# The first attention's weights of three images turned by VectorE and DMAs instead of TensorE, with the values stationary and new orders on every engine

## What was changed

For images 1, 2 and 3 `turn_weights` and `read_turned` are gone. VectorE transposes a tile of exponentials within its 32x32 blocks (`transpose_blocks`), and for each pair of tiles 16 DMAs move groups of 32 partitions to their places (`move_blocks`: 16 x 64 KB a pair, 64 DMAs an image). Most are issued by SyncE, some by ScalarE. Image 0 keeps the transposes on TensorE. For all four images the operands of `attend` change places: the values are stationary, the turned weights move, so that channels lie on partitions; ScalarE copies the result out (`read_attended`) and eight TensorE transposes turn it back (`turn_attended`). `e0T` grows to eight tiles, and `hidden` and `combine_rows` now lie in it; `e1` grows from four tiles to eight. All orders are written out anew: PSUM uses go round the three slots, tiles of different images and parts are interleaved more, `down` is split by experts, and `h_lo_half` of image 2 goes from VectorE to GpSimd.

```diff
+QUADS = P // 32
+PAIRS = T // 2
+MOVES = QUADS * QUADS
+SLOTS = 3
...
+        blocks = sb("blocks", [P, 2, QUADS, 2, N // QUADS])
+        e0T = sb("e0T", [P, PAIRS * 2 * N])
+        by_quad = e0T[:, :].rearrange("p (r h a x) -> p r h a x", r=PAIRS, h=2, a=QUADS)
+        by_query = e0T[:, :].rearrange("p (t a m j) -> p t m a j", t=T, a=QUADS, m=T)
+        hidden = e0T[:, Q * N:2 * Q * N].rearrange("p (q n) -> p q n", q=Q)
+        combine_rows = e0T[:, 0:Q * N].rearrange("p (q n) -> p q n", q=Q)
...
+            def move_blocks(n, r, a):
+                pair = moved(n, r)
+                eng.wait_ge(blocks_done, 2 * pair + 2)
+                eng.wait_ge(total_filled[r // 2], SUM_PLACE["attended", n - 1] + 1)
+                if n > 2:
                     for k in range(K):
-                        eng.wait_ge(hidden_done[k], Q * n)
-                spread = scratch.rearrange("(q e t) n -> e q (t n)", e=2, q=Q)
-                for k in range(K):
-                    for h in range(2):
-                        parts = slice(h * Q // 2, (h + 1) * Q // 2)
-                        for e in range(2):
...
+            move_blocks(1, 0, 1)
+            move_blocks(1, 0, 0)
+            move_blocks(1, 0, 3)
+            move_blocks(1, 1, 0)
+            move_blocks(1, 1, 2)
+            move_blocks(1, 1, 1)
+            move_blocks(1, 2, 2)
+            move_blocks(1, 2, 3)
+            move_blocks(1, 2, 0)
+            load_image(3)
+            move_blocks(1, 3, 0)
+            move_blocks(1, 3, 3)
+            move_blocks(1, 3, 2)
             load_tokens(1)
...
             def exp0(n, t):
                 slot, before = place(n, "scores", t)
                 eng.wait_ge(max_done, n * T + t + 1)
+                if n == 0 and t > 1:
+                    turned, turns = place(0, "turned", t - 2)
+                    eng.wait_ge(slot_filled[turned], turns + 1)
+                if n == 1 and t < 2:
+                    turned, turns = place(0, "turned", T - 2 + t)
+                    eng.wait_ge(slot_filled[turned], turns + 1)
+                if (n - 1) * T + t > 1:
+                    eng.wait_ge(blocks_done, (n - 1) * T + t - 1)
                 eng.activation(e0[:, t % 2, :], whole(slot), ACT.Exp, bias=negmax[:, t:t + 1],
                                accum_out=den[:, t:t + 1]).then_inc(slot_read[slot], 1)
 
-            def read_turned(n, t):
-                slot, before = place(n, "turned", t)
+            def read_turned(t):
+                slot, before = place(0, "turned", t)
                 eng.wait_ge(slot_filled[slot], before + 1)
-                copy(e0T[:, t % 2, :], whole(slot)).then_inc(slot_read[slot], 1)
+                copy(e0T[:, t * N:(t + 1) * N], whole(slot)).then_inc(slot_read[slot], 1)
+
+            def read_attended(n, k):
+                if n > 0:
+                    slot, before = place(n - 1, "attended")
+                    eng.wait_ge(slot_filled[slot], before + 1)
+                eng.wait_ge(total_filled[k], SUM_PLACE["attended", n] + 1)
+                copy(attended[:, cols(k)], total[k][:, :]).then_inc(total_read[k], 1)
 
             def exp1(n, t):
...
+            def move_blocks(n, r, a):
+                pair = moved(n, r)
+                eng.wait_ge(blocks_done, 2 * pair + 2)
...
+            for i in range(0, 3):
+                exp0(0, i)
+            read_turned(0)
+            read_turned(1)
+            exp0(0, 3)
+            read_turned(2)
+            read_turned(3)
+            for i in range(4, 7):
+                exp0(0, i)
+            h_high(1, 0, 1)
+            read_turned(4)
+            exp0(0, 7)
+            query_hi(1)
+            read_turned(5)
+            read_turned(6)
+            read_attended(0, 0)
+            read_turned(7)
+            for i in range(0, 3):
...
             def attend(n, t):
                 k, j = divmod(t, TK)
@@ -701,13 +882,35 @@
                     eng.wait_ge(slot_read[value], values_before + 1)
                 if j == 0 and SUM_PLACE["attended", n] > 0:
                     eng.wait_ge(total_read[k], SUM_PLACE["attended", n])
-                turned, before = place(n, "turned", t)
-                eng.wait_ge(slot_read[turned], before + 1)
+                if n == 0:
+                    turned, before = place(0, "turned", t)
+                    eng.wait_ge(slot_read[turned], before + 1)
+                    exps = e0T[:, t * N:(t + 1) * N].rearrange("p (m a j) -> p m a j", m=T, a=QUADS)
+                else:
+                    pair = moved(n, t // 2)
+                    eng.wait_ge(shuffled[pair % 2], 16 * MOVES * (pair // 2 + 1))
+                    exps = by_query[:, t]
                 for m in range(T):
-                    last = eng.matmul(total[k][:, tile(j)], e0T[:, t % 2, tile(m)], values[:, m, :],
+                    last = eng.matmul(total[k][:, tile(j)].rearrange("p (a j) -> p a j", a=QUADS), values[:, m, :], exps[:, m],
                                       start=(m == 0), stop=(m == T - 1))
                 if j == TK - 1:
                     last.then_inc(total_filled[k], 1)
+
+            def turn_weights(t):
+                scored, before = place(0, "scores", t)
+                eng.wait_ge(slot_read[scored], before + 1)
+                slot = fill(0, "turned", t)
+                for m in range(T):
+                    last = eng.transpose(slots[slot][:, m // TK, tile(m % TK)], e0[:, t % 2, tile(m)], ident[:, :])
+                last.then_inc(slot_filled[slot], 1)
+
+            def turn_attended(n, k):
+                eng.wait_ge(total_read[k], SUM_PLACE["attended", n] + 1)
+                slot = fill(n, "attended")
+                for j in range(TK):
+                    t = k * TK + j
+                    last = eng.transpose(slots[slot][:, k, tile(j)], attended[:, tile(t)], ident[:, :])
+                last.then_inc(attended_turned if k == 0 else slot_filled[slot], 1)
 
             def turn_cosine(n, k):
                 eng.wait_ge(cosT_done, K * n + k + 1)
@@ -733,7 +936,7 @@
                 eng.wait_ge(e1_done, n * T + t + 1)
                 for i in range(T):
...
+            attend(1, 0)
+            scores(1, 6)
+            scores(1, 7)
+            attend(1, 1)
+            attend(1, 2)
+            turn_cosine(0, 0)
+            turn_cosine(0, 1)
+            attend(1, 3)
+            queries(2)
+            gram(0, 0)
+            attend(1, 4)
+            for i in range(0, 3):
+                scores(2, i)
+            attend(1, 5)
+            gram(0, 1)
+            scores(2, 3)
+            gram(0, 2)
+            scores(2, 4)
+            attend(1, 6)
+            gram(0, 3)
+            attend(1, 7)
+            turn_attended(1, 0)
+            scores(2, 5)
+            turn_attended(1, 1)
...
+            for i in range(5, 8):
+                context_tile(0, i)
+            queries(3)
+            for i in range(0, 4):
+                attend(2, i)
+            turn_normed2(0)
+            attend(2, 4)
+            turn_cosine(1, 0)
+            turn_cosine(1, 1)
+            route(0)
+            attend(2, 5)
+            shared(0)
+            attend(2, 6)
+            attend(2, 7)
+            turn_combine(0)
+            turn_attended(2, 0)
+            expert(0, 0, 0)
+            turn_attended(2, 1)
+            for i in range(1, 4):
+                expert(0, 0, i)
+            expert(0, 1, 0)
+            project_values(3)
+            expert(0, 1, 1)
+            expert(0, 1, 2)
...
+            def transpose_blocks(n, t):
+                slot, before = place(n, "scores", t)
+                pair, half = moved(n, t // 2), t % 2
+                eng.wait_ge(slot_read[slot], before + 1)
+                if pair > 1:
+                    eng.wait_ge(shuffled[pair % 2], 16 * MOVES * (pair // 2))
+                eng.transpose(blocks[:, pair % 2, :, half, :].rearrange("p c (m j) -> p m c j", j=32),
+                              e0[:, t % 2, :].rearrange("p (m c i) -> p m c i", c=QUADS, i=32)).then_inc(blocks_done, 1)
...
-                eng.wait_ge(total_filled[k], SUM_PLACE["attended", n] + 1)
+                slot, before = place(n, "attended")
+                if k == 0:
+                    eng.wait_ge(attended_turned, n + 1)
+                else:
+                    eng.wait_ge(slot_filled[slot], before + 1)
                 for j in range(TK):
                     t = k * TK + j
-                    last = eng.scalar_tensor_tensor(out=tokens[n % 2][:, t, :], in0=total[k][:, tile(j)],
+                    last = eng.scalar_tensor_tensor(out=tokens[n % 2][:, t, :], in0=slots[slot][:, k, tile(j)],
                                                     scalar=rden[:, t:t + 1], in1=imageT[:, t, :],
                                                     op0=ALU.mult, op1=ALU.add)
-                last.then_inc(total_read[k], 1)
+                last.then_inc(half_added if k == 0 else slot_read[slot], 1)
 
             def add_context(n, k):
...
```

(129 more changed lines are left out.)

978 lines of the change are left out of this document (596 added, 382 removed).

## What the kernel has to compute

```python
def _L0_conv_ref(x, gn_w, gn_b, qkv_w, qkv_b, proj_w, proj_b):     # group norm (32 groups) + attention
    h = _group_norm(x, gn_w, gn_b).reshape(B, C, H * W)
    qkv = jnp.einsum('oc,bcn->bon', qkv_w, h) + qkv_b[None, :, None]
    q, k, v = jnp.split(qkv, 3, axis=1)
    attn = jax.nn.softmax(jnp.einsum('bcn,bcm->bnm', q, k) * C ** -0.5, axis=-1)
    h = jnp.einsum('bcm,bnm->bcn', v, attn)
    return x + (jnp.einsum('oc,bcn->bon', proj_w, h) + proj_b[None, :, None]).reshape(x.shape)

def _L1_attn_ref(x):
    xn = x / (jnp.linalg.norm(x, axis=-1, keepdims=True) + 1e-12)
    scores = jnp.einsum('bid,bjd->bij', xn, xn)
    return jnp.einsum('bij,bjd->bid', jax.nn.softmax(scores * scores, axis=-1), x)

def _L1_ffn_ref(x, ...):                                            # 8 experts of 64, top 2, and a shared one
    shared_out = silu(x @ shared_gate) * (x @ shared_up) @ shared_down
    probs = softmax(x @ router); combine = the two largest of probs, else 0
    y = einsum('enh,ehd->end', silu(einsum('nd,edh->enh', x, W_gate)) * einsum('nd,edh->enh', x, W_up), W_down)
    return shared_out + einsum('ne,end->nd', combine, y)

x = _L0_conv_ref(x, ...)              # x: (32, 128, 32, 32) float32
t = _to_tokens(x)                     # 32 x 1024 tokens of 128
t = t + _L1_attn_ref(_ln_t(t))
t = t + _L1_ffn_ref(_ln_t(t), ...)
```

## Where the time went without the edit

| what | before |
|---|---|
| median of 3 runs | 392.61 us (392.01 to 392.61) |
| the profiled execution, its own time | 391.73 us |
| its span on the slowest core | 389.9 us, 6179 instructions |
| spans of the 8 cores | 384.4 to 389.9 us |
| granted TensorE clock, mean of each core | 0.978 to 0.996 |
| TensorE busy | 365.9 us (94%), 2461 matmuls |
| VectorE busy | 214.3 us (55%) |
| ScalarE busy | 194.6 us (50%) |
| GpSimd busy | 55.1 us (14%) |
| DMA | 16.42 MB, 16% of the 16 engines' span |
| the chain that ended last | PE 76%, DVE 10%, issue 6%, ACT 3%, POOL 2%, DMA 2% |

### Profiler output for the unedited kernel

The page is one execution under the profiler, slowest core; times in us unless marked ns, Lnnn a source line. Parts: engine busy times, 40 slices in busy tenths (PEclk is TensorE's granted clock), DMA queues, the critical chain, the costliest instruction groups (busy, mean ns, idle before and its releaser), DMA issues.

```text
span 389.9 us, 6179 instructions; the slowest of 8 cores (384.4 to 389.9 us)
## 1 busy us (share of the span) xinstructions
PE 365.9 (94%) x2461; PEld 325.9 (84%) x2461; DVE 214.3 (55%) x571; ACT 194.6 (50%) x272; POOL 55.1 (14%) x54
## 2 busy tenths in 40 slices
PE   5889998999999999898999999798999999999696
PEld 4779897899899899677999999676999899778575
DVE  2463639775914783868702763767510614986534
ACT  1456636374973646446373655345374874314220
POOL 2020005000500022025200010025000100060031
PEclk9699999999999999999999999989999999999899
DMA  3430010001100000037100000017100000080083
GB/s 88 112 89 0 18 63 31 2 10 55 45 2 0 2 0 2 1 51 219 60 0 3 0 2 0 3 39 182 54 2 2 0 2 1 19 201 27 32 164 106
DMA packets 12268, 16.42 MB, mean 42 GB/s; under 512 B 4112, under 2 KB 5584, under 8 KB 12240
## 3 DMA queue, kind: packets, MB, share of 16 engines
q1 hardware_dynamic: 11264, 15.71, 15.7%
q10 hardware_dynamic: 976, 0.33, 0.4%
HBM read 13.80 MB, written 2.23 MB: 41 GB/s over the span
## 4 chain that ended last, share of the span: by engine, by line
PE 76%; DVE 10%; issue 6%; ACT 3%; POOL 2%; DMA 2%; POOLq 0%; SPq 0%; DVEq 0%
PE total L736 15%; PE total L707 12%; PE slot L629 7%; PE slot L630 7%; PE slot L632 7%; PE slot L694 6%; PE total L792 6%; PE slot L623 3%; PE slot L625 3%; PE slot L624 3%; PE slot L678 2%; DVE negmax L965 2%; POOL hidden L386 2%; DMA image<-in_x 2%; ACT e L477 1%
## 5 line engine op out<-in xcount | busy, mean ns | idle before, releaser
L965 DVE TENSOR_REDUCE negmax<-slot 128x1 f32<-128x1024 f32 x32 | 39.1, 1220 | 51.0 <-PE slot L632 50.9
L736 PEld LDWEIGHTS total<-x,e 128*128 128x128 f32 x512 | 61.2, 192 | 2.1
L707 PE MATMUL total<-values,e0T 128*128 128x128 f32 x512 | 62.7, 276 | 0.0
L707 PEld LDWEIGHTS total<-values,e0T 128*128 128x128 f32 x512 | 61.1, 192 | 1.6
L736 PE MATMUL total<-x,e 128*128 128x128 f32 x512 | 61.5, 275 | 0.0
L477 ACT ACTIVATE e<-slot,negmax 128x1024 f32<-128x1024 f32 x32 | 35.7, 1115 | 48.8 <-DVE negmax L965 48.5
L490 ACT ACTIVATE e<-slot 128x1024 f32<-128x1024 f32 x32 | 32.6, 1019 | 33.8 <-PE slot L632 33.8
L516 ACT ACTIVATE silu<-slot 128x512 f32<-128x512 f32 x32 | 19.1, 597 | 37.9 <-PE slot L625 37.9
L465 ACT ACTIVATE e0T<-slot 128x1024 f32<-128x1024 f32 x32 | 32.7, 1021 | 10.4 <-PE slot L694 10.1
L694 PE MATMUL slot<-ident,e 128*128 128x128 f32 x256 | 33.5, 274 | 3.4 <-ACT e L477 2.8
L492 ACT ACTIVATE e<-e 128x1024 f32<-128x1024 f32 x32 | 33.9, 1060 | 1.0
(11 more groups left out here) (170 smaller groups left out, 605.8 us busy)
## 6 DMA issues: line engine op xcount, KB each, us to landing
combine_rows<-combine_scratch SPq DMA_DIRECT2D x32, 256.0 KB, 8.3
image<-in_x SPq DMA_DIRECT2D x8, 256.0 KB, 3.2
imageT<-in_x_tokens SPq DMA_DIRECT2D x4, 512.0 KB, 5.0
out<-tokens SPq DMA_DIRECT2D x8, 256.0 KB, 2.0
hidden<-in_L_ffn_W_gate SPq DMA_DIRECT2D x1, 256.0 KB, 6.2
hidden<-in_L_ffn_W_up SPq DMA_DIRECT2D x1, 256.0 KB, 6.5
routed_down<-in_L_ffn_W_down SPq DMA_DIRECT2D x4, 64.0 KB, 2.1
hidden<-in_L_conv_qkv_w ACTq DMA_DIRECT2D x1, 192.0 KB, 5.1
```

The lines of the kernel that those rows point to most:

```text
L707: last = eng.matmul(total[k][:, tile(j)], e0T[:, t % 2, tile(m)], values[:, m, :], start=(m == 0), stop=(m == T - 1))
L736: last = eng.matmul(total[k][:, tile(j)], e1[:, t % RING, tile(i)], x1[n % 2][:, t, :], start=(t == 0 and j == 0), stop=(t == T - 1 and j ...
L965: eng.tensor_reduce(negmax[:, t:t + 1], whole(slot), AX.X, ALU.max, negate=True).then_inc(max_done, 1)
```

## Timing with the edit

Change in run time: -8.5%.

| | before | after |
|---|---|---|
| median | 392.31 us (391.24 to 392.61) | 358.88 us (357.35 to 360.03) |
| ratio | | 0.915 (95% interval 0.9111 to 0.9189) |
| the profiled execution, its span | 391.73, 389.9 us | 357.35, 355.6 us |
| spans of the 8 cores | 384.4 to 389.9 us | 354.6 to 355.6 us |
| granted TensorE clock of the cores | 0.978 to 0.996 | 0.990 to 0.995 |

The account below looks back on a forecast made before the run. TensorE, busy for 365.9 us of a 389.9 us span, was taken to bound the kernel where the change acts. 392.6 - 20.9 (transposes, net) - 5 (old waits filled) + 7 (new waits) = 373.7 us; predicted 374 us, range 365 to 387.

Parts of the forecast that it names:

- 20.9 us net from the transposes: TensorE's path: 25.1 us of transposes removed, 4.2 us added, products unchanged; net minus 20.9 us.
- lost 2 us to orders and route: TensorE's waits: 5 us of old waits filled by the new orders, against 7 us of new waits from the longer route.
- What TensorE is rid of: TensorE: 192 of 256 transposes go, 25.1 us at 0.131 us each; 32 of the attended result come, 4.2 us.
- The swap of operands costs nothing: Products of values and weights: still 512 records of 128 columns, the same 62.7 us with operands swapped.
- I take 5 us: TensorE's waits for shared expert (7.9 us) and gating (3.0 us): new orders can fill them; 5 us taken.
- I take 7 us of new waits: VectorE transposes (29 us more) and DMAs landing 3.2 us after issue, not covered everywhere: 7 us of new waits.
- strongest way to slower: In-order queues expose VectorE and DMAs at every pair: 12 pairs at 3.2 us, nothing filled, 410 us; slower has chance 0.09.

Follow-up runs that it names:

- e0T: Not a run but a buffer: the turned exponentials (weights) that the products read; room for four pairs of tiles in the changed kernel, two in the old orders with the new route.

## Looking back

### Why the prediction had the direction right and the size wrong

**The main cause.** The kernel became 33.4 us faster, from 392.3 to 358.9. Some 20 us of it are TensorE's 192 transposes, and about 13 us are the new orders on all engines, net of 4.8 us of transposes that the change adds. Four corners show it. The kernel before (391.1 us when measured beside these runs) took 372.1 us in its old orders with the transposes left out and nothing in their place. The changed kernel took 378.7 us with 192 transposes of a constant tile put back on TensorE. So the transposes are worth 19.0 us in the old orders and 19.8 in the new, and the rest of the change 12.4 us with them and 13.2 without, each good to about 1 us. What the orders bring is mostly waiting that goes: between the old orders without transposes and the changed kernel TensorE's idle time fell from 25.2 to 12.4 us.

The forecast had 20.9 us net from the transposes and then lost 2 us to orders and route. The first came out at 14 to 15 us (19 to 20, less 4.8 of busy time for the added ones), so it had been put 6 us too high. The second came out as a gain of 17 to 18 us where a loss of 2 had been put, and these 20 us made the forecast fail.

**What TensorE is rid of: read rightly as busy time, too high as time of the kernel.** The forecast took 25.1 us for 192 transposes and 4.2 us for the 32 added. The trace of after has 25.4 us less and 4.8 us more. In the time of the kernel the 25.1 us count for 19 to 20. In the old orders a part of the loss is seen in the profile: with the transposes gone TensorE's idle time rose by 1.2 us, and its busy time fell by only 19.9, as the experts' products took 83.1 us in the mean of the eight cores and not 81.5, and the clocks granted to the cores fell from between 0.978 and 0.996 to between 0.972 and 0.986.

**The swap of operands costs nothing: right.** 512 records of 128 columns took 62.7 us with the turned weights stationary and 62.9 us with the values stationary.

**"I take 5 us" of the old waits: the step that failed first.** In the kernel before, TensorE waited 7.9 us for `shared_hidden` (1.9, 2.3 and 3.7 us at images 0, 1 and 3) and 3.0 us for `hidden`, which frees an expert's PSUM slot. The forecast took half of it without a reason in the profile; the changed kernel is rid of 10.4 of the 10.9 us. The profile had the reason to expect it. At image 3 TensorE's order had router, shared expert and two experts in a row, and at images 0 and 1 little stood between them. Meanwhile VectorE ran nineteen small operations behind the router's result, nearly all of them waiting for the one before, ahead of `shared_hidden`. Here are the first and the last of them in the tail of the kernel before, where the router's products end at 357.3 us (start, us, engine, line, operation):

```profile
357.36 0.29 DVE L1052 TENSOR_REDUCE raw_logits<-slot 128x64 f32<-128x128 f32 x1 [2.38 <-PE slot L760]
...
362.33 0.27 DVE L1100 TENSOR_TENSOR combine<-probs,picked 128x64 f32<-128x64 f32 x1
362.63 1.22 DVE L1025 TENSOR_TENSOR shared_hidden<-shared_silu,slot 64x1024 f32<-64x1024 f32 x1
```

That is 6.5 us from the first start to the last end (363.9 - 357.4), and the order had less than that to lay over it. At image 2, where two context products stood between router and shared expert and one more ahead of the experts, TensorE did not wait for `shared_hidden`. The same nineteen operations stand in the changed kernel. What is new there is work of TensorE between router and experts: at images 0 and 1 three of the attention's products two images on (2.0 us each), and at image 3 five blocks of the down projections of image 2, which could be moved there because `down` is split by experts.

For images 0 and 1 a run bears this out. With router and shared expert put behind all eight of those products, the changed kernel took 374.8 us instead of 358.9, and a wait for `shared_hidden` (1.9 us at image 0) and waits for an expert's slot (3.2 us) came back, with 6.7 us of others that the old kernel did not have. The other engines' orders were not turned back with it, so the 15.9 us are not what this piece brought. For image 3, whose wait was the longest and fell from 3.7 to 0.5 us, the reason is read from the order and no run tested it. The same holds for the 3.0 us for `hidden`: they stood ahead of the next image's second attention, and the slot waits that came back stand ahead of experts.

**A wait can cost more than its length: not in the forecast at all.** Behind a wait the granted clock may fall from full (2.4 GHz) to half (1.2 GHz) for some us. In the kernel before, TensorE waited 2.3 us for `shared_hidden` at 250 us. Here are the stretches around it on the slowest core (the number ahead of DMA share and GB/s is the granted clock), and then the first product behind the same wait on that core and on core 4:

```profile
240.00:250.00 10.00, 10.00 (x80) 9.47 (x79) 5.08 (x19) 5.30 (x7) 0.00 (x0) 1.00 0.01 2
250.00:256.00 6.00, 3.73 (x11) 2.59 (x10) 4.98 (x16) 1.08 (x3) 0.00 (x0) 0.73 0.00 0
...
252.63 0.73 PE L623 MATMUL slot<-x_hi,gate_hi 128*128 128x512 f32 x1 [2.27 <-DVE shared_hidden L1025]
...
250.91 0.50 PE L623 MATMUL slot<-x_hi,gate_hi 128*128 128x512 f32 x1 [2.25 <-DVE shared_hidden L1025]
```

On the slowest core the products behind the first take 0.63 us each where they took 0.39 ahead of the wait; on core 4 they stay at 0.39. It is not the same on every core: behind the wait of 1.9 us at image 0 the clock fell on two of the eight, behind this one on four, and behind the one of 3.7 us on all eight. The time of the kernel is that of the slowest core, so it pays for the unlucky ones.

The products of the experts took 79.7 to 84.2 us on the eight cores before, and 77.0 to 77.2 on all eight after, with the same 192 records. With the 192 transposes back in the new orders they took 77.0 to 77.1; with router and shared expert behind all eight products of the attention, and waits back in front of the experts, 77.4 to 82.8. So 2.5 to 7 us a core went with the waits. The Trainium skill describes the pattern in "TensorE: Matmul & The Clock Gate", "HAM oscillation — how this bites in real kernels": a burst of matmuls, a wait, and a next burst that starts at the lower clock. The traces here agree for the wait of 3.7 us on all eight cores, and for the one of 2.3 us on four of them.

**"I take 7 us of new waits" for the longer route: the second step that failed.** The forecast priced a pair's move at the 3.2 us that one DMA of 256 KB took to land (those of 64 KB land in 2.0), and took a part of it as exposed. Both halves of that were off, in opposite directions. The move is three times as long: a DMA holds the issuing queue for 0.6 us, and 16 of them hold it for 9.6. And it is hidden: TensorE waited 0.4 us for it, once. It does not hide by itself. With the same 192 DMAs, all on SyncE's queue, in the old orders the kernel took 511.9 us, with 118.2 us of waiting for them, 9.9 us at each of 12 pairs. The forecast's strongest way to slower was this one: 12 pairs at 3.2 us, 410 us in all. Its mechanism is real, and its price a pair was a third of what was measured. Moved by 48 DMAs with the same bytes the wait was 47.0 us, so it is the number of issues that costs in the main.

In the new orders other work stands between a pair's DMAs and its products. At image 3 the first pair's DMAs start at 176 us and its products at 205.5. For the last pair the DMAs are issued until 218.8 us and its products start at 223.3, and that was enough too. The changed kernel also has room for four pairs in `e0T` instead of two, and issues 32 of the DMAs from ScalarE's queue. What each of these helps beside the orders was not tried.

**Keeping GpSimd apart: not in the forecast.** In the kernel before, VectorE's normalising operations take 341 ns and up to 2378 ns beside a GpSimd operation; in the changed one the longest of the 96 takes 347 ns. In the kernel before no wait of TensorE names them, so this is not shown to be part of the 33 us. In the changed kernel it matters: with two GpSimd operations of 1.04 us right behind each of the eight powers that the layer norms take, where VectorE normalises, it took 366.5 us, 7.6 more, with 5.5 us of TensorE waiting for these very operations. What the same separation would bring in the old orders wasn't tried.

**What stays open.** Why 25 us of transposes cost 19 to 20 at the end of the kernel is shown only in part: in the old orders lower clocks account for some of it; in the new ones TensorE's busy time grew by 21.2 us in the mean of the cores and its idle time fell by 1.1, and why 24.9 us of transposes add only 21.2 of busy time is not shown. How the 13 us divide between single pieces of the new orders is not separated: the move of the router was tested in a mixture that has waits of its own, and the pieces at image 3, the larger `e0T` and the split `down` were not tested alone.

### What to carry to other kernels

Price an order by the chain that it has to cover: add up the small dependent operations between two steps of the busy engine (here 6.5 us) and count how much independent work stands between those steps; when such work is there, expect the whole wait to go, and with it the clock that was lost behind it on some of the cores. Moving one engine's order without the others can cost more than it was worth. A longer route is no cost in itself if the order and the buffers give it distance: 192 DMAs cost 0.4 us of waiting in the changed kernel and 118 in the old orders with fewer buffers and one queue. Price a route of many small DMAs by issues times the time that one holds its queue, not by the landing time of one.

### What the runs showed of the hardware

- A DMA holds SyncE's queue for about 0.6 us at issue, at both sizes seen: 597 ns for 64 KB, 611 ns for 256 KB (medians of 192 and 48). From ScalarE's queue, in the changed kernel, the median is 620 ns of 32. A quarter of the issues with the same bytes took 71 us of waiting away.
- The same wait lowers TensorE's clock on some cores and not on others. In the kernel before it fell behind a wait of 1.9 us on two of eight cores, behind one of 2.3 us on four and behind one of 3.7 us on all eight. Of two cores with the same waits one kept a clock of 1.000 and took 365.9 us, the other had 0.977 and took 371.7.
- VectorE beside GpSimd: a TENSOR_SCALAR from SBUF to SBUF went from 341 ns to as much as 2378, a CAST of 512 columns from 0.39 us to 0.92, a small TENSOR_TENSOR with both inputs in SBUF from 0.17 to 1.55. A TENSOR_REDUCE from PSUM (1.22 us) and the new STREAM_TRANSPOSE did not stretch:

```profile
93.66 2.40 POOL L461 TENSOR_TENSOR imageT<-imageT,vp_bias_rows 128x1024 f32<-128x1024 f32 x1 [19.11 <-DMA imageT<-in_x_tokens]
94.27 1.24 DVE L1269 STREAM_TRANSPOSE blocks<-e 128x1024 f32<-128x1024 f32 x1
95.43 0.92 DVE L1251 CAST up_hi<-e 128x512 fp32r<-128x512 f32 x1
```

  Both ran beside a GpSimd addition of 2.40 us; the block transpose took its usual 1.24 us and the cast behind it more than twice its usual time. "SBUF — State Buffer" of the Trainium skill, "Who interferes with whom", says that copies, casts and TENSOR_SCALARs of VectorE can run in a two-port mode that shuts out GpSimd, or is shut out by it, for a whole instruction, that an operation with two inputs in SBUF contends with a GpSimd instruction that reads SBUF, and that a TENSOR_REDUCE never contends on this chip. The traces here agree for the cast (0.92 us), the TENSOR_SCALAR (2378 ns), the small TENSOR_TENSOR (1.55 us) and the TENSOR_REDUCE (1.23 us at most).
- The block transpose of 128x1024 in f32 costs 1.233 us, as much as a row maximum over the same tile (1.221).
